# Eleven projection units of the next tile placed among U1, V1 and U2

### Which function is being tuned?

```python
def _L0_attn_ref(x):                        # x: (2, 8192, 1024), 8 heads of 128
    h = rmsnorm(x, attn_norm_w)
    x = x + linear_attention(h, Wq, Wk, Wv, Wo, attn_out_norm_w)   # causal, state S += k^T v
    h = rmsnorm(x, mlp_norm_w)
    return x + silu(h @ Wgate) * (h @ Wup) @ Wdown                 # 1024 -> 4096 -> 1024

def _L0_ffn_ref(x):                         # rank 256
    P = x @ U1
    H = gelu(P @ V1 + b1)                   # 256 -> 4096
    return (H @ U2) @ V2 + b2               # 4096 -> 256 -> 1024

x = layernorm(x + _L0_attn_ref(x))
x = layernorm(x + _L0_ffn_ref(x))
```

### What does the change do?

The q and k units 0 to 10 of the next tile move into this tile: three behind U1, one ahead of each of V1's groups of four from the second on (seven), one behind U2. For that the normalised input gets buffers of its own (`na`, `nc`), q and k move to the place of `ha` and `hc`, the GELU's results have four places where they had eight, q and k units use two PSUM banks where they used four, and `LAG` goes from 4 to 3. The next tile's squares go from GpSimd to ScalarE, `x + x1` from GpSimd (in the o stage) to VectorE (in the gate stage). VectorE converts weights three blocks ahead (`LEADD`) where it was four, and in V1 and U2 both engines convert them later than before. GpSimd sums all eight parts for a layer norm, so each norm has two mean matmuls where it had four. The second block of the down projection waits for the last product only ahead of its last eighth. The first Gram group accumulates chunk by chunk over eight banks; the symmetric copies all go to ScalarE.

```diff
+LEADD = 3
-LAG = 4
+LAG = 3
+VBANK = (0, 1, 4, 5)
+QK = [("q", i) for i in range(8)] + [("k", i) for i in range(8)]
+EARLY = 3
 def tile_stream(t):
-    s = [b for b in WALL if b[0] not in ("v2",) and not (t > 0 and b in (("q", 0), ("q", 1)))]
-    s = [(t,) + b for b in s]
-    if t + 1 < NT:
-        s += [(t + 1, "q", 0), (t + 1, "q", 1)]
+    s = [(t,) + b for b in (QK if t == 0 else QK[EARLY + 8:])]
+    s += [(t,) + b for b in WALL if b[0] in ("v", "o", "g", "u", "d", "u1")]
+    more = [(t + 1,) + b for b in QK[:EARLY + 8]] if t + 1 < NT else []
+    s += more[:EARLY]
+    for i in range(8):
+        s += [(t, "v1", i), (t, "u2", i)] + more[EARLY + i:EARLY + i + 1]
     return s + [(t, "v2", 0), (t, "v2", 1)]
...
# GpSimd
-            def sums(key, t, c0, acc, sq_first=True):
+            def sums(key, t):
-                for kc in range(1, KC - 1):
+                for kc in range(1, KC):
...
-                    gp.tensor_tensor(xa(t, oc), xa(t, oc), xb(t, oc), ALU.add).then_inc(*up("z0", t, oc))
...
                     if half == 0 and t + 1 < NT:
-                        gp.wait_ge(*on("r2_mm", t))
-                        h_stats(t + 1)
-                sums((1, t), t, 0, 0)
+                        for kc in range(1, KC):
+                            gp.wait_ge(*on("x_sq", t + 1, kc))
...
+                            gp.tensor_tensor(tmp(2), tmp(0) if kc == 1 else tmp(2), tmp(kc % 2), ALU.add).then_inc(*up("h_sum", t + 1, kc))
+                if t + 1 < NT:
+                    h_scale(t + 1, 0, 4)
+                sums((1, t), t)
                 if t + 1 < NT:
-                    h_scale(t + 1)
+                    h_scale(t + 1, 4, KC)
# TensorE
-            def ln_stats(key, t):
+            def ln_stats(key):
                 take(4, "ln_m", key)
-                pe.wait_ge(*on("ln_sum", key, KC - 2))
+                pe.wait_ge(*on("ln_sum", key, KC - 1))
...
+                mean(4, tmp(2)).then_inc(*up("ln_mm", key, 0))
                 take(5, "ln_var", key)
-                pe.matmul(ps[5][:, :], sb["onesD"][:, :], tmp(3), start=True, stop=False)
-                pe.matmul(ps[5][:, :], sb["onesD"][:, :], tmp((KC - 1) % 2), start=False, stop=True).then_inc(*up("ln_mm", key, 1))
+                mean(5, tmp(3)).then_inc(*up("ln_mm", key, 1))
...
+                    for p in range(8 if g == 0 else 0):
+                        if cc == 0:
+                            take(p, "G_sum", g, p)
+                        last = gram(g, p, cc)
...
-                for i in range(2 if t > 0 else 0, 16):
+                for i in range(EARLY + 8 if t > 0 else 0, 16):
                     qk_unit(t, i)
-                    if t > 0 and i == 9:
-                        ln_stats((2, t - 1), t - 1)
+                if t > 0:
+                    ln_stats((2, t - 1))
...
                         if oc == 0:
+                            pe.wait_ge(*on("m_c", t, half * HALF + HALF - 2))
+                        pairs(n, bank, lambda kc: part("ma", 8 + kc), lambda kc: part("mc", 8 + kc), 0, KC - 1, False, False)
+                        if oc == 0:
                             pe.wait_ge(*on("m_c", t, half * HALF + HALF - 1))
-                        pairs(n, bank, lambda kc: part("ma", 8 + kc), lambda kc: part("mc", 8 + kc), 0, KC, False, True).then_inc(*up("used", n))
+                        pairs(n, bank, lambda kc: part("ma", 8 + kc), lambda kc: part("mc", 8 + kc), KC - 1, KC, False, True).then_inc(*up("used", n))
...
-                two_units(POS[t, "u1", 0], POS[t, "u1", 1], 0, 1, ha, hc, lambda kc: ("z_c", t, kc), lambda: ln_stats((1, t), t))
+                two_units(POS[t, "u1", 0], POS[t, "u1", 1], 0, 1, ha, hc, lambda kc: ("z_c", t, kc))
+                ln_stats((1, t))
+                if t + 1 < NT:
+                    for i in range(EARLY):
+                        qk_unit(t + 1, i)
                 for kk in range(2):
                     pe.wait_ge(*on("p_c", t, kk))
...
                 for oc in range(IC + LAG):
+                    if t + 1 < NT and oc % 4 == 0 and 0 < oc < IC:
+                        qk_unit(t + 1, EARLY + oc // 4 - 1)
                     if oc < IC:
-                        bank = (oc + 2) % 4
+                        bank = VBANK[oc % 4]
...
                 if t + 1 < NT:
-                    qk_unit(t + 1, 0)
-                    qk_unit(t + 1, 1)
+                    qk_unit(t + 1, EARLY + 7)
# VectorE
+                        if ic < KC:
+                            v.wait_ge(*on("x1", t, ic))
+                            v.tensor_tensor(xa(t, ic), xa(t, ic), xb(t, ic), ALU.add).then_inc(*up("z0", t, ic))
...
-                ln_finish((1, t))
+                if t + 1 < NT:
+                    for kc in range(4):
+                        h_part(t + 1, kc)
+                ahead(POS[t, "u1", 1] + LEADD)
+                ln_var((1, t))
+                if t + 1 < NT:
+                    for kc in range(4, KC):
+                        h_part(t + 1, kc)
+                ln_mr((1, t))
...
+                ahead(POS[t, "v1", 0] + 1)
                 for oc in range(IC):
-                    if oc % 2 == 0:
-                        ahead(POS[t, "v1", oc // 4] + oc % 4 // 2 + LEAD)
+                    g = oc // 4
...
+                    if oc % 4 == 0:
+                        ahead(POS[t, "u2", g])
+                    if oc % 4 == 2:
+                        ahead(POS[t, "u2", g] + 1)
...
+                    if t + 1 < NT and oc % 4 == 3:
+                        ahead(POS[t, "u2", g] + 2)
+                        if g < 7 and (EARLY + g) % 2 == 1:
+                            qk_ev(t + 1, EARLY + g)
# ScalarE
                         else:
+                            if t + 1 < NT and oc < 4:
...
+                                for kc in (2 * oc, 2 * oc + 1):
...
+                                    s.activation(tmp(kc % 2), xb(t, kc), AF.Square).then_inc(*up("x_sq", t + 1, kc))
...
-                ln_finish((1, t))
+                if t + 1 < NT:
+                    for kc in range(4):
+                        h_part(t + 1, kc)
+                ahead(POS[t, "u1", 1] + LEAD)
+                ln_mean((1, t))
+                if t + 1 < NT:
+                    for kc in range(4, KC):
+                        h_part(t + 1, kc)
+                ln_rsqrt((1, t))
```

More of the change, by code:

```diff
@@ L269, in h_stats, with h_scale @@
                         gp.tensor_tensor(tmp(2), tmp(0) if kc == 1 else tmp(2), tmp(kc % 2), ALU.add).then_inc(*up("h_sum", t, kc))
[L271 to L279, removed]
+            def h_scale(t, k0, k1):
+                rbuf, hf, ring = (3, 0, 2) if t == 0 else (6, 8, 4)
+                if k0 == 0:
+                    gp.wait_ge(*on("h_r", t))
+                    if t > 0:
+                        gp.wait_ge(*on("m", t - 1, IC - 1))
+                        gp.wait_ge(*on("m_c", t - 1, IC - 1))
+                for kc in range(k0, k1):
+                    if kc >= ring:
+                        gp.wait_ge(*on("h_c", t, kc - ring))
+                    gp.tensor_tensor(tmp(hf + kc % ring), xa(t, kc), tmp(rbuf), ALU.mult).then_inc(*up("hf", t, kc))
             def ln_apply(key, t, kcs):
@@ L297, in pool_program @@
             h_stats(0)
-            h_scale(0)
+            h_scale(0, 0, KC)
             for t in range(NT):
                 if t > 0:
-                    gp.wait_ge(*on("h_c", t, KC - 1))
-                    sums((2, t - 1), t - 1, 0, 0)
+                    sums((2, t - 1), t - 1)
                     gp.wait_ge(*on("ln_mr", (2, t - 1)))
@@ L378, in two_units, with na, nc_ @@
                     pairs(n, bank, fa, fc, KC - 1, KC, False, True).then_inc(*up("used", n))
+            def na(kc):
+                return part("na", kc)
+            def nc_(kc):
+                return part("nc", kc)
             def ha(kc):
@@ L437, in values @@
                             kc = 2 * j + kk
-                            pe.matmul(ps[c][:, :], cut("ha", kc * 512 + c * 128, 128), slot("rb", n, kk * 512, 512),
+                            pe.matmul(ps[c][:, :], cut("na", kc * 512 + c * 128, 128), slot("rb", n, kk * 512, 512),
                                       start=kc == 0, stop=False)
-                            last = pe.matmul(ps[c][:, :], cut("hc", kc * 512 + c * 128, 128), slot("rd", n, kk * 512, 512),
+                            last = pe.matmul(ps[c][:, :], cut("nc", kc * 512 + c * 128, 128), slot("rd", n, kk * 512, 512),
                                              start=False, stop=kc == KC - 1)
@@ L491, in pe_program, with gram @@
             pe.wait_ge(*on("mask"))
+            def gram(g, p, cc):
+                r, c0, w = PIECES[p]
+                o = ((g * 4 + cc) % 8) * 1024
+                for name in ("gb", "ge"):
+                    last = pe.matmul(ps[(g * NP + p) % 8][:, 0:w], cut(name, o + r * 128, 128), cut(name, o + c0, w),
+                                     start=cc == 0 and name == "gb", stop=cc == 3 and name == "ge")
```

(89 more changed lines are left out.)

147 lines of the change are left out of this document (79 added, 68 removed).

### What does the profiler show before the change?

How to read it: one execution, slowest core, us unless ns; L and a number is a source line. 1 busy time by engine, 2 the same in 40 slices (tenths; PEclk the granted TensorE clock), 3 DMA queues, 4 the chain that set the end, 5 groups by cost and what they waited for, 6 DMA issues and landing times.

```text
span 3042.0 us, 37799 instructions; the slowest of 8 cores (2981.8 to 3042.0 us)
## 1 busy us (share of the span) xinstructions
PE 2796.2 (92%) x12348; PEld 2286.6 (75%) x12348; DVE 1771.7 (58%) x2005; ACT 1300.4 (43%) x1780; POOL 659.8 (22%) x469
## 2 busy tenths in 40 slices
PE   7997999999998899989997999989998999899984
PEld 6886888788876687778875787878776887788763
DVE  6674445554656655564667555655576455546675
ACT  5552234433434544433445435434445344424452
POOL 0001201322121242240121324131221513101302
PEclk9997899889987899999999999999987899999997
DMA  6321342434442352434543333534433424444421
GB/s 180 118 91 35 104 135 68 145 125 135 145 129 93 102 159 70 158 120 145 146 125 104 120 110 104 174 125 145 132 115 101 133 78 131 131 139 146 139 90 49
DMA packets 98222, 364.25 MB, mean 120 GB/s; under 512 B 11248, under 2 KB 11248, under 8 KB 97520
## 3 DMA queue, kind: packets, MB, share of 16 engines
q1 hardware_dynamic: 95472, 353.44, 37.4%
q0 software_dynamic: 2560, 8.39, 0.7%
HBM read 353.40 MB, written 8.39 MB: 119 GB/s over the span
## 4 chain that ended last, share of the span: by engine, by line
PE 68%; issue 10%; ACT 8%; DVE 7%; DMA 4%; POOL 3%; DVEq 0%; ACTq 0%; POOLq 0%; SPq 0%
PE ps L358 22%; PE ps L359 22%; PE ps L502 6%; DMA rr<-wall 4%; ACT rb L938 3%; POOL t L322 3%; PE ps L438 2%; PE ps L440 2%; PE ps L622 2%; DVE t L843 1%; DVE t L837 1%; ACT t L1070 1%; PE ps L623 1%; PE ps L532 1%; PE ps L533 1%
## 5 line engine op out<-in xcount | busy, mean ns | idle before, releaser
L660 DVE SCALAR_TENSOR_TENSOR rd<-rb,rr 128x1024 fp32r<-128x1024 f32 x600 | 842.3, 1414 | 572.1 <-ACT rb L938 572.0
L358 PE MATMUL ps<-ha,rb 128*128 128x512 f32 x2624 | 1051.7, 401 | 23.5 <-DVE hc L809 20.5
L359 PE MATMUL ps<-hc,rd 128*128 128x512 f32 x2624 | 1044.8, 398 | 0.0
L938 ACT ACTIVATE rb<-rr 128x1024 fp32r<-128x1024 f32 x600 | 624.9, 1050 | 446.2 <-DMA rr<-wall 401.1
L358 PEld LDWEIGHTS ps<-ha,rb 128*128 128x128 f32 x2624 | 509.7, 194 | 136.5 <-issue 31.3
L359 PEld LDWEIGHTS ps<-hc,rd 128*128 128x128 f32 x2624 | 509.3, 194 | 107.7 <-issue 2.8
L358 PE MATMUL ps<-ma,rb 128*128 128x512 f32 x1024 | 415.3, 406 | 39.4 <-DVE mc L665 39.4
L359 PE MATMUL ps<-mc,rd 128*128 128x512 f32 x1024 | 412.7, 403 | 0.0
L322 POOL TENSOR_TENSOR t<-t,t 128x512 f32<-128x512 f32 x128 | 165.4, 1292 | 966.2 <-ACT t L1070 966.2
L358 PEld LDWEIGHTS ps<-ma,rb 128*128 128x128 f32 x1024 | 201.9, 197 | 85.1 <-issue 42.9
L502 PE MATMUL ps<-gb 128*128 128x512 f32 (+3 forms) x576 | 198.8, 360 | 38.9 <-DVE ge L715 38.9
(11 more groups left out here) (160 smaller groups left out, 3664.2 us busy)
## 6 DMA issues: line engine op xcount, KB each, us to landing
rr<-wall SPq DMA_DIRECT2D x610, 512.0 KB, 4.0
xst<-xp SPq DMA_DIRECT2D x48, 512.0 KB, 4.0
x<-xt SPq DMA_DIRECT2D x4, 2048.0 KB, 10.8
y<-x POOLq DMA_DIRECT2D x32, 256.0 KB, 3.2
vec<-vecs SPq DMA_DIRECT2D x1, 28.5 KB, 1.8
```

Source lines behind the costliest of these rows:

```text
L358: pe.matmul(ps[bank][:, :], slot("rb", n, kc * 128, 128), fa(kc), start=start and kc == k0, stop=False)
L359: last = pe.matmul(ps[bank][:, :], slot("rd", n, kc * 128, 128), fc(kc), start=False, stop=stop and kc == k1 - 1)
L660: v.scalar_tensor_tensor(slot("rd", i), slot("rb", i).bitcast(F32), -(T - 1), slot("rr", i), ALU.mult, ALU.add).then_inc(*up("wd", i))
L938: s.activation(slot("rb", i), slot("rr", i), AF.Copy, scale=1.0 / T).then_inc(*up("wb", i))
```

### How fast was the old version?

| what | value |
|---|---|
| time, median of 3 runs | 3017.38 us |
| the profiled execution's own time | 3043.49 us |
| its span on the slowest core | 3042.0 us |
| span of the 8 cores | 2981.8 to 3042.0 us |
| mean granted TensorE clock, cores 0 and 7 | 0.966 and 0.931 |
| TensorE (PE) busy | 2796.2 us, 92% of the span |
| VectorE (DVE) busy | 1771.7 us, 58% |
| ScalarE (ACT) busy | 1300.4 us, 43% |
| GpSimd (POOL) busy | 659.8 us, 22% |
| chain that ended last | PE 68%, issue 10%, ACT 8%, DVE 7%, DMA 4%, POOL 3% |

### What was expected?

TensorE was taken to bound the kernel, its matmuls filling nearly all of the span. Terms 62 + 6 + 17 + 22 + 10 - 12 = 105 us gave a forecast of 2,912 us, range 2,855 to 2,970.

### Faster or slower?

Faster: a run takes 4.2% less time than it did.

The kernel with the change took 2,928.61 us (median of 6), the kernel before 3,027.1 us (median of 6, beside it). The ratio is 0.9579, 95% interval 0.9503 to 0.9655: faster by 4.2%. Medians here include executions in which the cores of one die ran at a lower clock; the ratios leave these out. The profiled execution took 2,902.59 us, with a span of 2,901.1 us on its slowest core (core 4); TensorE is busy for 94% of it, where it was 92%.

What follows compares the result with a forecast made beforehand.

Steps and rivals of the forecast that it cites:

- 62 us from V1 and U2: Seven units among V1 and U2, weights converted later: some 18 us back in three tiles, 8 us in the last.
- three units ahead of V1: In the 15.0 us before V1, three more units hide the layer norm's chain: about 2 us net per tile, 6 us.
- The down projection: It waits 39.4 us for the last product; holding back only its second block's last eighth wins about 22 us.
- a busier VectorE: Cost of 12 us, together with the layer norm at the tile's end, now only five units behind V2.
- The mean matmuls: Each layer norm goes from four to two, at most 1.22 us each; eight layer norms give about 17 us.
- The Gram group: Accumulating the first Gram group chunk by chunk takes perhaps 10 of 38.9 us of waiting.
- The risk of VectorE being late among V1 and U2: Strongest way to slower: each of 21 groups waits some 6 us for VectorE, giving 3,040 us; slower had chance 0.06.

### Why the time was right and its reasons mostly wrong

The forecast was 2,912 us, faster by 105 us; measured were 2,928.61 us in the median and a ratio of 0.958, about 127 us of 3,027. The number held by luck: 95 us were forecast for U1 to V2, the mean matmuls and the Gram group, where between nothing and 13 us came, and 22 us for the gate and down stages, where 97 came.

**The main cause.** VectorE now converts weights three blocks ahead where it was four, and in the o stage it converts behind the eviction. ScalarE converts four ahead; while both aimed at the same block, VectorE had to wait in line for ScalarE's half of it, and ScalarE made that half only after work that waited for VectorE. That ring took 7.45 us for a pair of gate and up units that TensorE does in 7.25 us, so VectorE could never make up a delay that it brought from the o stage. With three ahead in the gate and down stages as the only edit to the kernel before, the ratio was 0.979; with the o stage's order added it was 0.962 (0.953 to 0.971), against 0.958 for the whole change. On core 0 these edits took 87.0 us off the span; the whole change took 113 to 122 us off on cores at a like clock, so they are about three quarters of it. Taking three ahead away from the changed kernel, in the gate and down stages alone, made these stages 38.5 us longer on core 0.

**The step that failed first: 62 us from V1 and U2.** The prediction held that seven units in the gaps of V1 and U2 would bring 18 us back in each of three tiles, with 8 us in the last tile, and that three units ahead of V1 would bring 6 us more by hiding the layer norm's chain. In the second tile V1 and U2, without the units, did fall, from 87.7 to 76.5 us: 11.2 us, 60% of that term. But it was not the filling that shortened them: with the eight units put behind U2, where nothing stands among V1 and U2, these took 72.9 us. It was what else the change did there. The later conversion of weights is the likeliest part, as the wait for the GELU went, but it was not tried alone: the shorter lag and the other banks came with it. And in the second tile 6.6 us went back. U1 without its three units (3.63 us each, an estimate) took 28.3 - 10.9 = 17.4 us where it took 15.8: TensorE waits 5.0 us for the split of the scaled input of the first unit, where a net gain of 2 us was forecast. V2 took 13.8 us where it took 8.8: behind U2 only one unit is left to hide the split of U2's result, TensorE waits 2.5 us there for the remainder of V2's weights, and the granted clock of that window fell from 1.00 to 0.78. From U1 to the next tile's attention the whole block won 4.7 us in that tile and lost 0.4 us over all four on core 0; on a core that kept a higher clock, in the kernel with the split of the down block alone undone, it won 13 us over all four. In the last tile the forecast 8 us did come in V1 and U2 (82.5 to 74.7 us on that core). The prediction had read the stall rightly (ScalarE before a transfer that could not start) and given the gain to the filling, which it did not need.

**The down projection: 22 us forecast, 65.7 us measured.** The place was right and the mechanism wrong. The wait for the last product was put to be cut by holding back only the last eighth of a block; with that split undone alone, all down halves kept their length to 0.1 us. It was VectorE's place in line that made the last product late: VectorE finished that product's remainder 12.3 us into the down half before, and 2.6 us after. Three ahead in the gate and down stages, alone in the kernel before, shortened that half in the second tile from 70.6 to 59.3 us.

**The gate stage: nothing forecast, 31.6 us measured.** The first gate half fell from 125.1 to 117.0 us in the second tile. The order of the o stage gives 6.3 us of that, by a shorter wait for the split input of the first unit and the clock that it cost (0.97 before, 1.00 with that order). `x + x1` and the squares off GpSimd give 8 us over the four tiles (measured by putting them back, an effect near the edge of what this run can tell). The prediction took a busier VectorE for a cost; in the gate stage VectorE had idle time enough, and what limited it was whom it waited for.

**The mean matmuls: 17 us forecast, none seen.** In the last tile, where no unit stands behind U1, the U1 stage took 18.2 us with two mean matmuls where it had taken 15.9 us with four. What the prediction left out is where they stand. Before, they stood between the two U1 units, so that the chain behind them (variance, root, scaling and split of U1's result) ran beside the second unit; after, they stand behind both units, and TensorE waits 9.1 us for the chain's end where it waited 5.0. The last of the mean matmuls and the first matmul of V1, core 0, before and then after:

```profile
2842.26 1.02 PE L404 MATMUL ps<-t,onesD 128*128 128x512 f32 x2
2852.38 0.76 PE L612 MATMUL ps<-pa,rb 128*128 128x512 f32 x1 [5.01 <-DVE pc L665]
...
2745.01 1.88 PE L410 MATMUL ps<-t,onesD 128*128 128x512 f32 x4
2755.97 0.77 PE L649 MATMUL ps<-pa,rb 128*128 128x512 f32 x1 [9.09 <-DVE pc L701]
```

**The Gram group: 10 us forecast, none seen.** The wait is 35.8 us where it was 38.9, and the stage up to the Gram matrix took 265.7 us on core 0 where it took 259.5, at a granted clock of 0.95 and 0.96; in the four other kernels with the new order it took 260.0 to 266.7.

**The risk of VectorE being late among V1 and U2** came true in kind, 27.7 us over 21 waits for the remainder of the units' weights, not at the 6 us each that would have made the kernel slower.

The granted clock moved with the waits: 0.97 and 0.93 in the gate and down halves that had them, 1.00 in the same halves without. The Trainium skill, TensorE: Matmul & The Clock Gate, Part 1, says that the array's clock is gated by how busy it has been; the trace agrees: in the first down half TensorE waited 8.7 us and the half fell by 11.7 us, as its busy time fell too, from 61.93 to 58.90 us. A wait taken away here also made the matmuls behind it faster.

### What carries over to other kernels?

When two in-order engines prepare the same stream, each for the other's next step, let the second one aim a step behind the first: a wait that looks harmless on an engine that is idle 42% of the time can close a ring that is slower than the bottleneck. In a profile, look at the waits of the helping engine for its partner (here 572.0 us in 429 waits of VectorE for ScalarE, shown by no wait of TensorE under that name) before filling the gaps with moved work. And where a change bundles many edits, do each one alone: here four numbers did half of it.

### What did the runs show that was not expected?

A VectorE instruction with two inputs from SBUF took longer beside GpSimd: in the o stage of the kernel after, the same split of 128x512 took 0.74 us while GpSimd was idle and 1.79 us beside one of its sums, and the conversion of a block took 1.22 us where GpSimd was idle and 1.46 us and more beside its work. The Trainium skill, SBUF — State Buffer, SBUF: two separate sides, says that such an instruction and one of GpSimd that reads SBUF exclude each other on a port pair that they share; the trace agrees in kind. Yet with GpSimd's work put back the gate halves lost only 8 us of 468: slower instructions on VectorE cost little, once it no longer waited in a ring. In the ring they may have mattered more: one of the two conversions of each period stood beside GpSimd's product for the SiLU and took 1.46 us where the other took 1.23, and these 0.23 us are about what the ring was slower than TensorE (7.45 against 7.25). No run takes that product off GpSimd, so this is not shown.

Putting the eight units behind U2, in place of among V1 and U2, gave the lowest times of all, 2,851.29 to 2,854.08 us: there V2 took 9.0 us again, at a granted clock of 1.00, where it took 13.8 us at 0.78 with the units woven in.
